# Four-layer graph network: the heads' normalisation on VectorE, leaked logit rows by DMA, the fourth MLP bias added a stage earlier

## The edit

VectorE normalises each half of a head straight from its PSUM bank (reciprocal, then multiply), at tiles 9 and 5 of its loop; the raw copies on ScalarE and the multiplies on GpSimd are gone. The leaked destination logits are written beside the plain ones (`ed` becomes one 128x128 buffer with two groups of 8 columns, single instead of double), transposed and stored together, and one transfer per head loads both rows; no engine leaks a row any more. The residual copy `r_x` is written by VectorE with the fourth MLP bias already added, in the second adjacency stage. Besides, the transposes of the last block, `make_g` and `weigh_v` use 128 rows or columns in place of the 74 that exist. The diff, cut to its core:

```diff
-        ed = sb("ed", [P, 2, H])
         nmax = sb("nmax", [P, 2])
         rsum = sb("rsum", [P, 8])
-        rs_raw = sb("rs_raw", [P, 2, TA])
...
-        edrow = s32[0:H, o:o + NP]
+        edrow = s32[0:ED, o:o + NP]
         PR1 = s32[:, o:o + NP]
         PR = [PR0, PR1]
         o += NP
+        ed = s32[:, o:o + P]
...
-        scratch = nc.dram_tensor("e_dst_rows", [H, NP], F32, kind="Internal").ap()
+        scratch = nc.dram_tensor("e_dst_rows", [H, 2, NP], F32, kind="Internal").ap()
...
-            sp.dma_start(scratch, edrow).then_inc(ed_stored, 16)
-            sp.wait_ge(ed_stored, 16)
+            sp.dma_start(scratch[:, 0, :], edrow[0:H, :]).then_inc(ed_stored, 16)
+            sp.dma_start(scratch[:, 1, :], edrow[ED - H:ED, :]).then_inc(ed_stored, 16)
+            sp.wait_ge(ed_stored, 16 * 2)
 
             def load_d(h, b):
-                sp.dma_start(drow[:, b, 0, :], scratch[bass.ts(h, 1), 0:N][0].partition_broadcast(P)).then_inc(ld_d[b], 16)
+                sp.dma_start(drow[:, b, :, :], scratch[bass.ts(h, 1), :, 0:N][0].partition_broadcast(P)).then_inc(ld_d[b], 16)
...
-            pool.wait_ge(ld_mlp, 16 * 5)
-            pool.wait_ge(x2_kept, T)
-
-            def normalise(h, half, t0, nt):
-
-                e = enc[:, t0:t0 + nt, bass.ts(h, HD)]
-                return nc.gpsimd.tensor_tensor(e, e, rs_raw[:, half, 0:nt].unsqueeze(2).broadcast_to([P, nt, HD]), ALU.mult)
-
-            for h in range(H):
-                if h:
-                    pool.wait_ge(rec_ready, 2 * h)
-                    normalise(h - 1, 1, TA, T - TA).then_inc(norm_done, 1)
-                for t in range(h, T, H):
-                    pool.wait_ge(o_done, h * T + TA)
-                    nc.gpsimd.tensor_tensor(r_x[:, t, :], r_x[:, t, :], brow[:], ALU.add).then_inc(b4_added, 1)
-                pool.wait_ge(rec_ready, 2 * h + 1)
-                normalise(h, 0, 0, TA).then_inc(norm_done, 1)
...
-                if before_end(t, 1):
-                    keep_x2(t, b)
-
-            def keep_x2(t, b):
-                act.wait_ge(x2_ready, t + 1)
-                nc.scalar.activation(r_x[:, t, :], x2[:, b, :], ACT.Copy).then_inc(x2_kept, 1)
...
-            def raw(h, half, bank, t0, nt):
-
-                src = ps[:, bank, 0:nt * HW].rearrange("p (t d) -> p t d", t=nt)
-                nc.scalar.activation(enc[:, t0:t0 + nt, bass.ts(h, HD)], src[:, :, 0:HD], ACT.Copy)
-                return nc.scalar.activation(rs_raw[:, half, 0:nt], src[:, :, HD], ACT.Copy)
-
-            def leak(h, hh, loads):
-                act.wait_ge(ld_d[hh], 16 * loads)
-                nc.scalar.activation(drow[:, hh, 1, :], drow[:, hh, 0, :], ACT.Copy, scale=LEAK).then_inc(leak_ready, 1)
...
                     nc.scalar.activation(PR[s % 2][:, 0:N], G[:, s % 2, :], ACT.Exp, scale=-1.0,
                                          bias=nmax[:, s % 2:s % 2 + 1]).then_inc(p_ready, 1)
                     if not (first and s == 0):
-                        take_pt(n - 1, (s - 1) % 2)
-                    if t == 3 and not (first and hh == 0):
-                        act.wait_ge(o_done, (2 * hp + hh) * T)
-                        if not (first and hh == 1):
-                            act.wait_ge(norm_done, 2 * (2 * hp + hh - 1))
-                        raw(2 * hp + hh - 1, 1, 7, TA, T - TA).then_inc(enc_b, 1)
-                    if t == 5 and hh == 0:
-                        leak(2 * hp + 1, 1, hp + 1)
-                    if t == 5 and hh == 1 and not ends:
-                        leak(2 * hp + 2, 0, hp + 2)
-                    if t == 8:
-                        act.wait_ge(o_done, (2 * hp + hh) * T + TA)
-                        if not (first and hh == 0):
-                            act.wait_ge(norm_done, 2 * (2 * hp + hh) - 1)
-                        raw(2 * hp + hh, 0, 6, 0, TA).then_inc(enc_a, 1)
+                        take_pt(n - 1, (s - 1) % (2 * T))
             exps(0)
-            with act.Fori(1, H // 2 - 1) as hp:
+            with act.Fori(1, H // 2) as hp:
                 exps(hp)
-            exps(H // 2 - 1, True)
-
-
-            act.wait_ge(norm_done, 2 * H - 1)
+
+
+            act.wait_ge(enc_a, H)
...
                 dve.wait_ge(x2_ready, t + 1)
+                v.tensor_tensor(r_x[:, t, :], x2[:, b, :], brow[:], ALU.add).then_inc(x2_kept, 1)
...
             def logits(t, b):
                 dve.wait_ge(e_ps, t + 1)
-                if later(t):
-                    dve.wait_ge(ed_ps, t - 1)
-                v.tensor_scalar(ed[:, b, :], ps[:, 6 + b, H:2 * H], back2[:, 1:2], None, ALU.mult).then_inc(e_ready, 1)
+                if at_least(t, 1):
+                    dve.wait_ge(ed_ps, t)
+                v.tensor_scalar(ed[:, 0:H], ps[:, 6 + b, H:2 * H], back2[:, 1:2], None, ALU.mult)
+                v.tensor_scalar(ed[:, ED - H:ED], ps[:, 6 + b, H:2 * H], back2[:, 1:2], LEAK, ALU.mult,
+                                ALU.mult).then_inc(e_ready, 1)
                 v.tensor_scalar(es[:, :, bass.ts(t, 1)], ps[:, 6 + b, 0:H].unsqueeze(2), back2[:, 1:2], 1.0 - LEAK,
                                 ALU.mult, ALU.mult).then_inc(e_ready, 1)
 
             def take_ed(t, b):
                 dve.wait_ge(ed_ps, t + 1)
-                v.tensor_copy(edrow[:, bass.ts(t, P)], ps[0:H, 6 + b, P:2 * P]).then_inc(ed_ready, 1)
-
+                v.tensor_copy(edrow[:, bass.ts(t, P)], ps[0:ED, 6 + b, P:2 * P]).then_inc(ed_ready, 1)
+
+            dve.wait_ge(ld_mlp, 16 * 4)
+            v.memset(ed, 0.0)
...
             dve.wait_ge(ay_done, T)
             ch(v.memset(Wh[:, :, :, HD:HW], 1.0))
+            v.memset(PR0[:, N:NP], 0.0).then_inc(pad_ready, 1)
+
+
+
             dve.wait_ge(e_ready, 2 * T)
+            dve.wait_ge(mask_ready, T)
+            dve.wait_ge(ed_stored, 16 * 2)
+            v.memset(PR1[:, N:NP], 0.0).then_inc(pad_ready, 1)
             v.memset(ps[64:P, 7, :], 1.0).then_inc(pad_ready, 1)
-
-
-
-            dve.wait_ge(mask_ready, T)
-            dve.wait_ge(ed_stored, 16)
-            KG = 1 + 2 * T
-            dve.wait_ge(ld_d[0], 16)
-            v.tensor_scalar(drow[:, 0, 1, :], drow[:, 0, 0, :], LEAK, None, ALU.mult).then_inc(leak_ready, 1)
+            dve.wait_ge(pad_ready, 3)
+            KG = 1 + 2 * T + 2 * 2
 
             def take_enc(ch, h, bank, t0, nt):
 
@@ -1127,9 +1114,10 @@
                 for s in range(2 * T):
                     hh, t = divmod(s, T)
                     n = hp * 2 * T + s
+                    h = 2 * hp + hh
                     b = s % 2
                     if t == 0:
-                        dve.wait_ge(leak_ready, 2 * hp + hh + 1)
+                        dve.wait_ge(ld_d[hh], 16 * (hp + 1))
                     if not (first and s < 2):
                         dve.wait_ge(p_ready, n - 1)
                     ch(v.scalar_tensor_tensor(out=G[:, b, :], in0=drow[:, hh, 0, :], scalar=es_pair[:, s:s + 1],
@@ -1141,12 +1129,16 @@
                     if t == T - 1:
                         dve.wait_ge(g_ready, n + 1)
                         v.memset(junk[:], 0.0).then_inc(d_used, 1)
-                    if t == 10:
-                        dve.wait_ge(enc_a, 2 * hp + hh + 1)
-                        v.reciprocal(rs_raw[:, 0, 0:TA], rs_raw[:, 0, 0:TA]).then_inc(rec_ready, 1)
+                    if t == 9:
+                        dve.wait_ge(o_done, h * T + TA)
+                        take_enc(ch, h, 6, 0, TA).then_inc(enc_a, 1)
+                        dve.wait_ge(enc_a, h + 1)
                     if t == 5 and not (first and hh == 0):
-                        dve.wait_ge(enc_b, 2 * hp + hh)
-                        v.reciprocal(rs_raw[:, 1, 0:T - TA], rs_raw[:, 1, 0:T - TA]).then_inc(rec_ready, 1)
+                        dve.wait_ge(o_done, h * T)
+                        take_enc(ch, h - 1, 7, TA, T - TA).then_inc(enc_b, 1)
+                        dve.wait_ge(enc_b, h)
...
             dve.wait_ge(g_ready, H * T)
+            dve.wait_ge(enc_a, H)
...
-            dve.wait_ge(b4_added, T)
...
-                tr(ps[0:H, 6 + b, P:2 * P], ed[:, b, :], ident[:]).then_inc(ed_ps, 1)
+                tr(ps[:, 6 + b, P:2 * P], ed, ident[:]).then_inc(ed_ps, 1)
...
-                        r = rows(j)
-                        last = tr(ps[0:r, 3 * (s % 2) + j // KD, bass.ts(j % KD, P)], PR[s % 2][:, j * P:j * P + r], ident[:])
+                        last = tr(ps[:, 3 * (s % 2) + j // KD, bass.ts(j % KD, P)], PR[s % 2][:, bass.ts(j, P)], ident[:])
...
-                w = rows(t)
                 for m in range(KD):
-                    last = parts(ps[:, 6, m * P:m * P + w], lambda a, k: m_parts[:, a, k, bass.ts(m, P)],
-                                 lambda a, k: x3T[:, a, k, bass.ds(t * P, w)], range(KD))
+                    last = parts(ps[:, 6, bass.ts(m, P)], lambda a, k: m_parts[:, a, k, bass.ts(m, P)],
+                                 lambda a, k: x3T[:, a, k, bass.ts(t, P)], range(KD))
...
```

(90 more changed lines are left out.)

## The program it belongs to

```python
x = layernorm(x + L0(x, adj))               # quantised graph convolution
x = layernorm(x + sym_norm(adj) @ x)        # here: the second adjacency stage
# third layer, 8 heads of 64 features
Wh = einsum('nf,hfd->hnd', x, W)
e_src = einsum('hnd,hd->hn', Wh, a1)
e_dst = einsum('hnd,hd->hn', Wh, a2)
e = leaky_relu(e_src[:, :, None] + e_dst[:, None, :], 0.2)
e = where(adj[None] > 0, e, -9e15)
att = softmax(e, axis=-1)
h = elu(einsum('hnm,hmd->hnd', att, Wh))
enc = transpose(h, (1, 0, 2)).reshape(N, -1)
out = relu(enc @ W1.T + b1); out = relu(out @ W2.T + b2)
out = relu(out @ W3.T + b3); out = out @ W4.T + b4
x = layernorm(x + out)
# fourth layer: dense attention over masked scores
x = layernorm(x + relu(softmax(masked(q @ k.T), axis=1) @ v))
```

## Where the time went without the edit

| | |
|---|---|
| median of 3 runs | 967.08 us |
| lowest, highest | 965.05, 967.51 us |
| profiled execution, its own time | 966.95 us |
| its span | 965.2 us |
| PE busy | 914.9 us, 95% |
| DVE busy | 714.2 us, 74% |
| ACT busy | 430.6 us, 45% |
| POOL busy | 65.4 us, 7% |
| chain that ended last | PE 75%, DVE 14%, DMA 5% |

### One profiled run, no edit

The page is one execution under the profiler, slowest core; times in us unless marked ns, Lnnn a source line. Parts: engine busy times, 40 slices in busy tenths (PEclk is TensorE's granted clock), DMA queues, the critical chain, the costliest instruction groups (busy, mean ns, idle before and its releaser), DMA issues.

```text
span 965.2 us, 15967 instructions
## 1 busy us (share of the span) xinstructions
PE 914.9 (95%) x6107; PEld 621.0 (64%) x6107; DVE 714.2 (74%) x1337; ACT 430.6 (45%) x455; POOL 65.4 (7%) x54
## 2 busy tenths in 40 slices
PE   5999999999999689999999999998998999999994
PEld 2444444444454389999999999994444665565541
DVE  5797975216455499999999999968697466776773
ACT  4682450111112177878878878775422212112110
POOL 0020000000000002212012011100000100000000
PEclk9999989999999989999999999999999999999996
DMA  9879120014210310000000000001000011121110
GB/s 359 340 164 342 42 77 0 0 35 154 84 60 29 127 65 30 1 30 30 1 30 29 0 29 0 0 0 58 0 1 1 30 41 41 40 79 40 41 51 17
DMA packets 19004, 60.30 MB, mean 62 GB/s; under 512 B 2235, under 2 KB 3643, under 8 KB 18958
## 3 DMA queue, kind: packets, MB, share of 16 engines
q1 hardware_dynamic: 18382, 56.79, 16.4%
q0 software_dynamic: 576, 2.88, 1.6%
HBM read 52.92 MB, written 3.87 MB: 59 GB/s over the span
## 4 chain that ended last, share of the span: by engine, by line
PE 75%; DVE 14%; DMA 5%; issue 2%; ACT 2%; SPq 1%; POOL 0%; DVEq 0%
PE ps L1506 21%; PE ps L1432 20%; PE ps L1380 17%; PE ps L1520 11%; DMA r_s<-in_adjT_dram 3%; PE ps L1550 2%; DVE r_s L944 2%; PE ps L1352 1%; PE ps L1652 1%; DMA r_xs<-in_adj_dram 1%; DVE bns L925 1%; DVE r_at L911 1%; DVE r_x L957 1%; DVE bns L960 1%; PE ps L1573 1%
## 5 line engine op out<-in xcount | busy, mean ns | idle before, releaser
L1506 PE MATMUL ps<-r_s,r_st 128*128 (+6 forms) x1936 | 218.2, 269 | 0.0
L1506 PEld LDWEIGHTS ps<-r_s,r_st 128*128 128x128 f32 (+3 forms) x1936 | 215.5, 188 | 0.0
L1135 DVE SCALAR_TENSOR_TENSOR r_at<-r_at,es_pair 128x1354 f32<-128x1354 f32 x88 | 151.9, 1726 | 7.0 <-ACT r_s L675 3.4
L1138 DVE CUSTOM_DVE_ANT_0 r_at<-r_at,r_s 128x1354 f32<-128x1354 f32 x88 | 144.6, 1644 | 3.8
L652 ACT ACTIVATE r_st<-ps 128x1408 f32<-128x1408 f32 x88 | 118.2, 1343 | 59.1 <-PE ps L1520 59.1
L1432 PE MATMUL ps<-r_y,r_s 128*128 (+3 forms) x924 | 107.1, 277 | 0.8 <-DVE r_s L1246 0.8
L1432 PEld LDWEIGHTS ps<-r_y,r_s 128*128 128x128 f16 x924 | 69.0, 98 | 38.1 <-DVE r_s L1246 1.0
L1432 PE MATMUL ps<-r_at 128*128 128x512 f16 (+1 forms) x363 | 82.7, 387 | 3.1 <-DVE r_at L1276 3.1
L1380 PE MATMUL ps<-r_xs,r_s 128*128 128x512 f16 x363 | 81.1, 387 | 2.2 <-DVE r_xs L997 2.2
L1380 PE MATMUL ps<-r_y,r_at 128*128 128x512 f16 x363 | 80.0, 379 | 0.0
L790 ACT ACTIVATE r_s<-r_s,nmax,k 128x1354 f32<-128x1354 f32 x11 | 16.7, 1516 | 119.6 <-DVE nmax L1271 119.6
(11 more groups left out here) (250 smaller groups left out, 1068.8 us busy)
## 6 DMA issues: line engine op xcount, KB each, us to landing
r_st<-in_adj_dram SPq DMA_DIRECT2D x22, 677.0 KB, 4.0
r_s<-in_adjT_dram SPq DMA_DIRECT2D x3, 2112.0 KB, 21.4
r_at<-e_dst_rows SPq DMA_DIRECT2D x8, 677.0 KB, 3.8
r_st<-in_adj_dram SPq DMA_DIRECT2D x6, 704.0 KB, 9.6
r_xs<-in_adj_dram SPq DMA_DIRECT2D x5, 704.0 KB, 11.7
r_y<-in_xT_dram SPq DMA_DIRECT2D x4, 704.0 KB, 11.0
out_dram<-r_x SPq DMA_DIRECT2D x10, 256.0 KB
r_x<-in_x_dram SPq DMA_DIRECT2D x1, 1792.0 KB, 10.7
```

The costliest lines, as they stand in the source:

```text
L1135: ch(v.scalar_tensor_tensor(out=G[:, b, :], in0=drow[:, hh, 0, :], scalar=es_pair[:, s:s + 1], in1=drow[:, hh, 1, :], op0=ALU.add, op1=ALU ...
L1138: v.tensor_tensor_reduce(out=G[:, b, :], in0=G[:, b, :], in1=mask[:, t, :], scale=-1.0, scalar=BIG, op0=ALU.add, op1=ALU.min, accum_out=nm ...
L1506: last = mm(ps[0:w, bank, c0:c0 + HW], PT[0:r, s % 2, j * P:j * P + w], Wh[0:r, j, bass.ts(h, 1), :].rearrange("p h d -> p (h d)"), start= ...
```

## On the chip

Change in run time: +0.30%.

| | before | after |
|---|---|---|
| median, 8 runs each | 966.17 us | 969.34 us |
| lowest to highest | 965.05 to 967.51 us | 967.26 to 971.2 us |
| ratio after to before, 95% interval | | 1.0030 (1.0020 to 1.0039) |
| span of the profiled execution | 965.2 us | 967.2 us |
| POOL busy | 65.4 us | 20.6 us |

The changed kernel is about 3.2 us slower, which is 0.3%: clear of zero, and right on the bound between "the same" and "slower". The larger set of runs of before has its median 0.9 us under the three runs shown ahead of the prediction. Part of the 3.2 us lies outside what the profiler sees: over its 8 runs the time of the changed kernel is on average 2.17 us longer than its span, from the first to the last instruction, while over 31 runs of before it is 1.80 us. What fills these 0.37 us no trace shows; less them, about 2.8 us of the loss are left for the span.

The account below looks back on a forecast made before the run. TensorE was taken to set the pace in the heads, so only the passage to the first head moves: +1.5, +0.35, +1.8 and -1.0 sum to +2.65 us, giving 969.7 us, range 967.0 to 972.5.

Parts of the forecast that it names:

- The place of the loss: From the second adjacency stage to the first head, where everything waits on the logit rows: nearly all of +2.65 us.
- the heads would give nothing back: Stage of the heads: TensorE is busy all 50.00 us from 430 to 480, so removing work beside it returns nothing.
- VectorE's two extra multiplies per head: In the heads: two multiplies per head, an estimated 0.5 us each, which VectorE's slack should hold.
- the wider last transpose is free: Last transpose widened from 74 to 128 columns: should cost nothing.
- hand-overs at the last tile: Last tile of the second adjacency stage: exposed bias add and wait for the single `ed` buffer, together +1.5 us.
- second store: Logit store before the first head: 2.25 us, becomes two issues, +0.35 us.
- twice the bytes in the load: Logit load before the first head: 4.35 us for 677 KB, twice the bytes about +1.8 us.
- no leak on VectorE: Before the first score: VectorE no longer makes the leaked row, -1.0 us.

## Afterwards

### Why the prediction was right

The time forecast was 969.7 us with a range of 967.0 to 972.5; measured were 969.34. The forecast loss was 2.65 us, the measured one 3.2 (966.17 to 969.34). The place of the loss, its parts and their signs came out. That the two times lie within 0.4 us is partly luck: the forecast was added to 967.08, the median of three runs, and the median of the larger set is 0.9 us lower, which made up for the loss having been put 0.5 us too low.

**The main cause.** The loss is the leaked logit rows, in the one place where nothing covers them: from VectorE's read of the last product of the second adjacency stage to the first head's first score. In this passage the logits go to DRAM and come back spread over 128 partitions, and no score can begin before they have landed. It grew from 15.86 to 19.25 us. With the leaked rows alone on the kernel before, the time rose by 2.8 us, ratio 1.0028 (1.0014 to 1.0042). With the two other parts alone, normalisation and bias by VectorE and the last tile's 74-wide forms as before, the ratio was 1.0000 (0.9988 to 1.0011). The largest term is the doubled load: with one row sent twice and nothing else, the first load took 6.15 us instead of 3.98 and the ratio was 1.0033 (1.0021 to 1.0045).

**That the heads would give nothing back: right.** The argument was that TensorE was busy for all 50.00 us of a stretch of 50, so work taken from the others cannot reach the end. After the change it is busy 50.00 of 50 again, while GpSimd went from 10.58 to 0 and ScalarE from 40.39 to 37.64. With the normalisation alone the ratio was 0.9995 (0.9981 to 1.0009). The best evidence is the stretch of the heads itself: after taking off what TensorE's granted clock cost there (it stood at half speed for the first 1.2 to 3.7 us, by the trace), it took 305.23 to 305.28 us in the kernel before, the changed one and six kernels between them. VectorE's two extra multiplies per head, estimated at 0.5 us, took 0.56 and 0.49, and were more than paid by its score operation falling from 1.73 to 1.63 us on average with GpSimd silent. The Trainium skill says in "SBUF — State Buffer", in the section "SBUF: two separate sides", that the port pair which VectorE and GpSimd share is an exclusive lock and that the loser waits, for a VectorE operation with two SBUF inputs too if the GpSimd operation reads SBUF. The trace of the kernel before agrees as far as it goes: from 430 to 530 us the three scores that met a GpSimd addition took 2.63 us, the others 1.59 to 1.63.

**That the wider last transpose is free: right.** The stretch of the heads took 306.46 us before and 306.28 after, with 88 such transposes in it; less the clock's share it is 305.26 in both.

**The four terms of the passage.** The forecast had put together the time of the added bias, of the wait for the single logit buffer `ed` and of the rest at the last tile as 1.5 us; the other three terms are the transfers and the leak on VectorE.

| term | forecast | measured |
|---|---|---|
| hand-overs at the last tile | +1.5 | +1.52 |
| second store | +0.35 | +0.69 |
| twice the bytes in the load | +1.8 | +2.19 |
| no leak on VectorE | -1.0 | -1.01 |
| sum | +2.65 | +3.39 |

The measured sum is that of one trace each; the time rose by 3.2 us, of which about 2.8 in the span. The two sizes that were off are both of DMA. The store term counted only the second issue, which indeed came 0.37 us later; but the second transfer also took 2.58 us where the single one had taken 2.25, so it added its own 0.33. The forecast gave no working for the 1.8 us of the load. The Trainium skill, in "DMA: Bandwidth & Descriptors", in the section "Anatomy of one DMA — SWDGE (gpsimd) path", fits a transfer of the software path as 2.0 us plus its bytes over 436 GB/s; by that fit the extra 677 KB would be an estimated 1.6 us. The measured increments are 2.19 us in the changed kernel and 2.17 with the row sent twice, so here, on loads issued by SyncE, the measurement is higher, about 320 GB/s for the added bytes (677 x 1024 bytes in 2.17 us). That the two increments agree so closely is chance: the first load took 3.98 to 4.35 us in the four kernels whose first head loads one row, and 6.15 to 6.72 us in the four that carry two.

The first term was the right size, and the runs divide it, roughly. The bias addition is 0.55 (normalisation and bias by VectorE, no rows: 8.68 us from the read of the last product to the store, where before had 8.13). The single buffer is 0.62 (9.65 us with one, 9.03 with two). The remaining 0.35 is put down to the further narrow multiplies and the wider copies; no run takes these alone. Each part is uncertain by 0.1 to 0.2, because TensorE's last transposition took 0.39 or 0.49 us where the clock had just fallen and 0.29 or 0.34 where it had not.

**What stays open.** Two edits of the changed kernel shortened the passage and did not shorten the kernel: with a plain first row it was 17.91 us long and with two buffers 18.69, instead of 19.25, and the ratios were 1.0035 (1.0022 to 1.0048) and 1.0040 (1.0027 to 1.0053) against 1.0030. The traces account for it, and what took the gain away is mostly TensorE's granted clock. The profiled span of the kernel with the plain first row is 1.1 us longer than that of the changed kernel (968.3 and 967.2): 0.75 was lost ahead of the passage (it was 0.79 behind by 142 us, just behind a dip of the clock near 130 us), the passage gave back 1.34, the clock's later rise in the first head cost 0.77, and a fall of the clock at the start of the fourth layer cost 0.9 net (the first twelve matmuls there took 4.44 us instead of 2.75, and the last product, 9.00 instead of 9.76, gave 0.8 back). With two buffers the same sum is +1.14, -0.56, +0.44, +0.88, together 1.9.

That fall at the start of the fourth layer is in none of the three traces with a short passage (before, normalisation alone, normalisation with bias) and in four of the five with a longer one; the changed kernel's own trace does not have it. So up to 0.9 us of the losses measured with the rows alone and with the row sent twice may be the clock's and not the passage's. How often it falls in the executions that were only timed, and whether a longer passage brings it about, no run here shows. Nor is the comparison of times finer than 0.4 us, since time less span is 2.0 to 2.2 us in the changed kernel, with two buffers and with the normalisation alone, and 1.8 us in the other kernels. So it is shown that the leaked rows cause the loss and that the passage grows by them; that shortening the passage shortens the kernel again is not.

### What to carry to other kernels

Before taking work off a helper engine, look at the engine that is full: where TensorE is busy 50.00 us in 50, time freed on GpSimd, ScalarE and VectorE is worth nothing, and only what the edit does at the stage's edges counts. A round trip through DRAM between two stages is exposed from the last hand-over to the landing, so for the first use there send the fewest bytes and derive the rest on chip: the on-chip leak cost 1.0 us, the bytes that replaced it 2.2. For the later heads, whose loads have a whole head of time, the same exchange is free, and just as worthless while TensorE is full. To judge a gain of 1 us, compare stretches of the trace and not whole spans, and take the granted clock's share off each stretch first.

### What was unexpected of the hardware

- TensorE's granted clock fell from full speed to half at the same place in some traces and not in others. From 740 to 750 us it was 0.83 on average in one kernel and 1.00 in another that has the same code there, and twelve matmuls took 4.44 instead of 2.75 us. How busy TensorE had been in the 10 us before does not tell the two apart: 7.75 us in the kernel before, where the clock did not fall, 7.75 with the row sent twice and 9.46 with the rows alone, where it did. A loss of 1.7 us at one place was followed by a gain of 0.8 us at another, 200 us later, so with differences of 1 us between kernels the clock has to be read over the whole span.
- The first head began at half clock in all eight traces, and the moment of the rise alone moved the stretch of the heads by up to 1.2 us (305.87 to 307.05) in kernels whose heads, with the clock's share taken off, took the same time to 0.05 us.
- A small second store beside a first one, 44 KB each, added 0.69 us to the round trip although both ran on the same queue at once: 0.37 for its later issue and 0.33 for its own longer way. The second of two took 2.56 to 2.59 us in four traces, a single one 2.04 to 2.31 in four.
